# A transformer block: diagonal score blocks computed in both forms and cut by GpSimd after the exponential

### Which function is being tuned?

```python
def attn(x, W_q, W_k, W_v, W_o, W_down_kv, W_up_k, W_up_v):   # x: 8 x 512 x 128
    q = x @ W_q
    latent_kv = (x @ W_k + x @ W_v) @ W_down_kv
    k_rec, v_rec = latent_kv @ W_up_k, latent_kv @ W_up_v     # 16 heads of 8
    scores = einsum('bhqd,bhkd->bhqk', q, k_rec) / sqrt(128)
    scores = scores * exp(-0.01 * abs(t[:, None] - t[None, :]))
    return (softmax(scores) @ v_rec) @ W_o
def ffn(x, w_gate, w_up, w_down):                            # int weights / 127
    return (silu(x @ w_gate.T) * (x @ w_up.T)) @ w_down.T    # hidden size 384
x = x + layernorm(attn(layernorm(x), ...))
x = x + layernorm(ffn(layernorm(x), ...))
```

### Which lines change?

A phase gets 40 slots: each head pair goes through five steps for its four key tiles. Step s fills queries from tile s on with form A of key tile s, and queries before tile s with form B of key tile s-1. So each diagonal block is computed in both forms, in two different steps, with the maximum rows in it. After the exponential GpSimd sets the half of each diagonal block that the form isn't right for to zero (`affine_select`), and the weighted sum of a step takes both key tiles. DVE's correction and the shift matmuls go. The probabilities get eight buffers and the weighted sum trails by four slots in place of two. GpSimd applies the normalisations in place of ACT. DVE multiplies q and k by the decay straight from PSUM, and does the gate product; ACT's copies of q, k and gate go. The slots of the other jobs move.

```diff
-SLOTS = 2 * T * NG
+STEPS = T + 1
+SLOTS = 2 * STEPS * NG
-LEAD = 12
+LEAD = 15
+MAX_STEPS = (0, 1, 2, 3, None, 4, 5, 6, 7, None)
+RING = 8
...
             def scores(n):
-                if kt < T - 1:
+                if step < T:
                     for e in range(2):
                         rows = side(e, ALL_ROWS)
-                        pe.matmul(score[:, n % 2, e, after], k_op[par][rows, KEY_A, h, keys],
-                                  q_op[par][rows, FORM_A, h, after], start=True, stop=True, skip_group_check=True)
-                if kt > 0:
+                        mm = pe.matmul(score[:, n % 2, e, after], k_op[par][rows, KEY_A, h, P * step:P * step + P],
+                                       q_op[par][rows, FORM_A, h, after], start=True, stop=True, skip_group_check=True)
+                if step > 0:
                     for e in range(2):
                         rows = side(e, ALL_ROWS)
-                        pe.matmul(score[:, n % 2, e, before], k_op[par][rows, KEY_B, h, keys],
-                                  q_op[par][rows, FORM_B, h, before], start=True, stop=True, skip_group_check=True)
-                for e in range(2):
-                    rows = side(e, ROWS)
-                    mm = pe.matmul(score[:, n % 2, e, keys], k_op[par][rows, KEY_A, h, keys],
-                                   q_op[par][rows, FORM_A, h, keys], start=True, stop=False, skip_group_check=True)
+                        mm = pe.matmul(score[:, n % 2, e, before], k_op[par][rows, KEY_B, h, P * step - P:P * step],
+                                       q_op[par][rows, FORM_B, h, before], start=True, stop=True, skip_group_check=True)
                 mm.then_inc(score_ready, 1)
-
-            def shift(n):
...
             def weighted(n):
-                pe.wait_ge(exp_done, SLOTS * p + n + 2)
+                pe.wait_ge(selected, SLOTS * p + n + 2)
...
+                if step < T:
+                    for i in range(HG):
+                        mm = pe.matmul(o_acc[32 * i:32 * i + 32, after], v[:, step, g * HG + i, :],
+                                       probs[:, (n + i // 2) % RING, i % 2, after], start=step == 0, stop=False,
+                                       skip_group_check=True)
+                if step > 0:
+                    for i in range(HG):
+                        mm = pe.matmul(o_acc[32 * i:32 * i + 32, before], v[:, step - 1, g * HG + i, :],
+                                       probs[:, (n + i // 2) % RING, i % 2, before], start=False, stop=step == T,
+                                       skip_group_check=True)
...
-                elif att and n % 2 == 0:
-                    weighted(n - 2)
+                if n % 2 == 0 and (post if n < 4 else att):
+                    weighted(n - 4)
...
-                    act.wait_ge(shifted, SLOTS * p + n + 1)
-                    wait(act, pv_done, SLOTS // 2 * p + n // 2 - 1)
-                    nc.scalar.activation(probs[:, n % 4], score[:, n % 2], ACT.Exp,
+                    act.wait_ge(score_ready, SLOTS * p + n + 1)
+                    wait(act, pv_done, SLOTS // 2 * p + n // 2 - RING // 2 + 1)
+                    nc.scalar.activation(probs[:, n % RING], score[:, n % 2], ACT.Exp,
                                          scale=SCORE_SCALE).then_inc(exp_done, 1)
...
-            def fix(n):
-
-                kt = n % GS // 2
-                dve.wait_ge(score_ready, SLOTS * p + n + 1)
-                block_ = score[:, n % 2, :, P * kt:P * kt + P]
-                nc.vector.tensor_tensor(block_, block_, fix_key[:, None, :].broadcast_to([P, 2, P]),
-                                        ALU.mult).then_inc(fixed, 1)
...
+                    elif kind in ("q", "k"):
+                        f = slice(0, 2) if kind == "q" else slice(2, 4)
+                        dve.wait_ge(job_done, number)
+                        wait(dve, part3_ready, 2 * j)
+                        nc.vector.tensor_tensor(forms[:, f, :], work[:, None, :].broadcast_to([P, 2, S]), grow[:],
+                                                ALU.mult).then_inc(job_read, 1)
+                    elif kind == "gate":
                         dve.wait_ge(tanh_ready, J * (p - 1) + i + 1)
...
+            def norm_apply(src, dst, which, tiles=range(T)):
+
+                for t in tiles:
+                    ins = nc.gpsimd.tensor_scalar(dst[:, t, :], src[:, t, :], moments[which][:, t, 0:1],
+                                                  rstd[which][:, t:t + 1], ALU.subtract, ALU.mult)
+                    if t % 2:
+                        ins.then_inc(normed[which], 1)
+
+            def select(n):
+
+                step = n % GS // 2
+                wait_alone(pool, "pool", exp_done, SLOTS * p + n + 1)
+                if step < T:
+                    block_ = probs[:, n % RING, :, P * step:P * step + P]
+                    ins = nc.gpsimd.affine_select(out=block_, in_=block_, compare_op=ALU.is_ge, fill=0.0, base=0,
+                                                  pattern=[[0, 2], [1, P]], channel_multiplier=-1)
+                if step > 0:
+                    block_ = probs[:, n % RING, :, P * step - P:P * step]
+                    ins = nc.gpsimd.affine_select(out=block_, in_=block_, compare_op=ALU.is_gt, fill=0.0, base=0,
+                                                  pattern=[[0, 2], [-1, P]], channel_multiplier=1)
+                ins.then_inc(selected, 1)
 
             for n in range(SLOTS):
+                if att:
+                    select(n)
```

More of the change, by code:

```diff
@@ L51 @@
 FORM_A, FORM_B, KEY_A, KEY_B = 0, 1, 1, 0
[L54 to L64, removed]
-LEAD = 12
+PRE = ((8, "xT", 0), (10, "q", 0), (12, "k", 0))
+NEXT = ((5, "v", 0), (33.5, "maxT", 4))
+ATT = ((3.5, "maxT", 1), (13.5, "maxT", 2), (23.5, "maxT", 3), (14, "oT", 0), (24, "oT", 1), (35, "oT", 2))
+POST = ((4, "oT", 3), (6, "aT", 0), (7, "y", 0), (16, "x1T", 0), (18, "gate", 0), (20, "up", 0),
+        (21, "gate", 1), (23, "up", 1), (25, "gate", 2), (27, "up", 2),
+        (29, "down", 0), (30, "down", 1), (31, "down", 2), (32, "down", 3))
+SPLIT_STEPS = ((13, "rest", 0, 0), (14, "rest", 0, 1), (16, "rest", 1, 0), (17, "rest", 1, 1),
+               (18, "third", 0, 0), (19, "third", 0, 1), (20, "third", 1, 0), (21, "third", 1, 1))
+SPLIT_STEPS_0 = ((12, "rest", 0), (14, "third", 0), (15, "rest", 1), (17, "third", 1))
+LEAD = 15
 MAX_TILES = 2
+MAX_STEPS = (0, 1, 2, 3, None, 4, 5, 6, 7, None)
+RING = 8
 def started(n):
@@ L107, in max_tiles @@
 def max_tiles(p, n):
-    g, first = (n + LEAD) // GS, (n + LEAD) % GS * MAX_TILES
+    g, step = (n + LEAD) // GS, MAX_STEPS[(n + LEAD) % GS]
     _, nxt, att, _ = runs(p)
-    if not (nxt if g >= NG else att):
+    if step is None or not (nxt if g >= NG else att):
         return g, ()
-    return g, range(first, first + MAX_TILES)
+    return g, range(MAX_TILES * step, MAX_TILES * step + MAX_TILES)
 def wait(eng, sem, n):
@@ L211, in sandwich @@
         ones_set, op_ones, v_zeroed, v_set = sem("ones_set"), sem("op_ones"), sem("v_zeroed"), sem("v_set")
[L212 removed]
         job_done, job_read = sem("job_done"), sem("job_read")
[L215 removed]
+        part1_ready, rest1_ready = sem("part1_ready"), sem("rest1_ready")
         part2_ready, part3_ready = sem("part2_ready"), sem("part3_ready")
         root_ready = [sem(f"root_ready_{n}") for n in ("x", "y", "x1", "f")]
[L218 removed]
         normed = [sem(f"normed_{n}") for n in ("x", "y", "x1", "f")]
[L220 removed]
+        tanh_ready = sem("tanh_ready")
         ln_step = [sem(f"ln_step_{n}") for n in ("x", "y", "x1", "f")]
@@ L277, in side, with split @@
             return slice(HALF * e, HALF * e + rows)
[L279 to L287, removed]
+        def split(eng, ops, j, step, half, forms_of):
+            f = slice(forms_of.start, forms_of.stop)
+            last = f.stop == 2 * half + 2
+            if step == "rest":
                 eng.wait_ge(part1_ready, 2 * j + half + 1)
-                ops.tensor_tensor(forms[:, f, :], forms[:, f, :], parts[:, 0, f, :], ALU.subtract).then_inc(rest1_ready, 1)
+                ins = ops.tensor_tensor(forms[:, f, :], forms[:, f, :], parts[:, 0, f, :], ALU.subtract)
+                if last:
+                    ins.then_inc(rest1_ready, 1)
             else:
                 eng.wait_ge(part2_ready, 2 * j + half + 1)
-                ops.tensor_tensor(parts[:, 2, f, :], forms[:, f, :], parts[:, 1, f, :], ALU.subtract).then_inc(part3_ready, 1)
+                ins = ops.tensor_tensor(parts[:, 2, f, :], forms[:, f, :], parts[:, 1, f, :], ALU.subtract)
+                if last:
+                    ins.then_inc(part3_ready, 1)
         def sync_phase(sp, p, par):
@@ L409, in scores @@
                 h = 2 * g + pair
[L410 to L412 removed]
+                after, before = slice(P * step, S), slice(0, P * step)
+                if step < T:
                     for e in range(2):
                         rows = side(e, ALL_ROWS)
[L415 to L417 removed]
```

(83 more changed lines are left out.)

91 lines of the change are left out of this document (28 added, 63 removed).

### What did one profiled run look like?

One profiled execution on the slowest core, in us unless ns is written; L12 is line 12 of the kernel. 1 busy time (PEld: TensorE's weight loads), 2 busy tenths in 40 slices (PEclk: granted clock), 3 DMA queues, 4 the chain that ended last, 5 costly groups with the idle time before them and its releaser, 6 DMA issues.

```text
span 692.6 us, 13489 instructions
## 1 busy us (share of the span) xinstructions
PE 552.7 (80%) x4048; PEld 228.7 (33%) x4048; DVE 525.4 (76%) x1783; ACT 423.7 (61%) x590; POOL 222.7 (32%) x242
## 2 busy tenths in 40 slices
PE   3137887887998879987887878988998899889825
PEld 1111433242343324432343323442344234323322
DVE  1449887896879768887886767996788889887434
ACT  3240675577747685677655685676756675667722
POOL 4000153016703373216712274125702231223120
PEclk9995799999999999999998999997999899989957
DMA  3695525352225325442324325161324320000000
GB/s 79 208 185 171 131 57 155 90 124 48 93 94 124 62 49 185 89 99 49 111 91 111 62 47 185 51 137 33 105 96 111 62 48 3 19 16 2 18 15 15
DMA packets 55502, 59.39 MB, mean 86 GB/s; under 512 B 7753, under 2 KB 42697, under 8 KB 55433
## 3 DMA queue, kind: packets, MB, share of 16 engines
q1 hardware_dynamic: 54872, 56.69, 31.9%
q0 software_dynamic: 560, 1.84, 0.9%
HBM read 30.26 MB, written 27.26 MB: 83 GB/s over the span
## 4 chain that ended last, share of the span: by engine, by line
PE 44%; DVE 21%; POOL 8%; issue 8%; ACT 8%; SPq 7%; DMA 2%; DVEq 1%; ACTq 0%; POOLq 0%
PE o_acc L459 12%; DVE max_junk L739 9%; PE rowscore L449 9%; SPq L321 4%; PE work L484 3%; PE work L521 3%; DVE stats L700 3%; PE work L525 3%; SPq L307 3%; PE score L415 3%; ACT probs L603 2%; PE work L500 2%; POOL forms L285 2%; PE score L435 2%; DMA q_op<-neg_max 2%
## 5 line engine op out<-in xcount | busy, mean ns | idle before, releaser
L739 DVE CUSTOM_DVE_ANT_0 max_junk<-rowscore,fix_row 128x512 bf16<-128x512 f32 x512 | 336.1, 684 | 66.3 <-PE rowscore L449 62.4
L603 ACT ACTIVATE probs<-score 128x1024 f32<-128x1024 f32 x256 | 261.5, 1021 | 165.9 <-PE score L435 164.8
L449 PE MATMUL rowscore<-k_op,q_op 48*128 48x512 bf16 x512 | 156.0, 416 | 42.9 <-DVE row_max L739 40.3
L459 PE MATMUL o_acc<-probs,v_op 128*32 128x512 f32 x960 | 142.0, 666 | 0.0
L729 DVE TENSOR_TENSOR score<-score,fix_key 128x256 f32<-128x256 f32 x256 | 109.1, 426 | 16.1 <-PE score L424 16.0
L449 PEld LDWEIGHTS rowscore<-k_op,q_op 48*128 48x128 bf16 x512 | 38.6, 94 | 208.9 <-DVE row_max L739 145.8
L857 POOL TENSOR_TENSOR rstd<-rstd,minus_half 128x4 f32<-128x4 f32 x32 | 32.6, 1017 | 170.8 <-DVE rstd L722 170.8
L415 PE MATMUL score<-q_op,k_op 51*128 51x256 bf16 (+2 forms) x384 | 63.3, 293 | 20.4 <-ACT probs L603 9.7
L435 PE MATMUL score<-q_op,shift_rows 51*128 51x128 bf16 x512 | 64.7, 228 | 8.5 <-DVE score L729 8.5
L420 PE MATMUL score<-q_op,k_op 51*128 51x256 bf16 (+2 forms) x384 | 62.3, 281 | 11.6 <-ACT probs L603 11.4
L867 POOL CAST neg_max<-max_rest 16x128 bf16<-16x128 f32 x32 | 9.0, 280 | 190.8 <-DVE max_rest L762 190.8
(11 more groups left out here) (118 smaller groups left out, 643.2 us busy)
## 6 DMA issues: line engine op xcount, KB each, us to landing
qk_rows<-parts SPq DMA_DIRECT2D x32, 384.0 KB, 3.2
q_op<-qk_rows SPq DMA_DIRECT2D x64, 192.0 KB, 3.9
k_op<-qk_rows SPq DMA_DIRECT2D x64, 192.0 KB, 4.8
qk_rows<-parts SPq DMA_DIRECT2D x32, 256.0 KB, 3.3
qk_rows<-parts SPq DMA_DIRECT2D x32, 128.0 KB, 3.1
q_op<-neg_max SPq DMA_DIRECT2D x192, 4.0 KB
x_in<-L_attn_x SPq DMA_DIRECT2D x8, 256.0 KB, 2.8
x_res<-L_attn_x SPq DMA_DIRECT2D x8, 256.0 KB, 4.8
```

Source lines behind the costliest of these rows:

```text
L449: pe.matmul(rowscore[:, e, :], q_op[batch][rows, FORM_A, h, P * qt:P * qt + P], k_op[batch][rows, KEY_A, h, :], start=True, stop=True).the ...
L459: mm = pe.matmul(o_acc[32 * i:32 * i + 32, :], v_op[par][:, kt, g * HG + i, :], probs[:, (n + i // 2) % 4, i % 2, :], start=kt == 0, stop= ...
L603: nc.scalar.activation(probs[:, n % 4], score[:, n % 2], ACT.Exp, scale=SCORE_SCALE).then_inc(exp_done, 1)
L739: nc.vector.tensor_tensor_reduce(out=max_junk[:, e, :], in0=rowscore[:, e, :], in1=fix_row[:, first:first + S], scale=1.0, scalar=-3.0e38, ...
```

### What were the times without the change?

| | before |
|---|---|
| time, median of three runs | 701.38 us |
| time of the profiled execution | 694.29 us |
| its span | 692.6 us |
| PE (TensorE matmul) busy | 552.7 us, 80% |
| DVE (VectorE) busy | 525.4 us, 76% |
| ACT (ScalarE) busy | 423.7 us, 61% |
| POOL (GpSimd) busy | 222.7 us, 32% |
| chain of waits: PE, DVE, POOL, issue, ACT | 44%, 21%, 8%, 8%, 8% |

### What was predicted before the run?

The array was taken to set the pace at about 77 us per batch of 32; 77 + 3 (added PE work) - 5 (idle gone) = 75 us, about 15 us under the profiled 694 us: 684 us, between 655 and 716.

### Faster or slower?

The kernel now needs 18.3% more time.

The kernel after takes 825.12 us (median of four runs, 823.31 to 831.05) against 701.74 us: a ratio of 1.183, 95% interval 1.177 to 1.189. The forecast was 684 us, at most 716. The profiled execution took 831.05 us, its span is 829.4 us; the profiled one before lies 7 us under its median and this one 6 us over, so the spans differ by 136.8 us where the medians differ by 123.4 us. Medians and ratios leave out runs more than 1.5% above the fastest of their kernel.

What follows compares the result with a forecast made beforehand.

Steps and rivals of the forecast that it cites:

- 5 of the 10 us of PE idle per batch: Waiting of the array in attention: 5 of its 10 us idle per batch were taken as gone.
- the round trip to DVE: From the array to DVE and back in every slot: forecast to go; 6.9 us idle before the shift in 410 us.
- a lighter DVE: DVE's work per batch: forecast to fall by 9 us and so free the row scores earlier.
- The forecast of array time: PE's work per batch of attention: forecast to rise by 3 us net.
- Weighted sums: On PE, per batch: four more at 1.19 us each and 12 sets in two pieces, some 6.5 us added.
- scores and shift: On PE, per batch: 8 more score fills add 4.4 us; the shift matmuls' 8 us go.
- The slower case: GpSimd, in order, holds selects behind normalisations and splits; array stands before weighted sums: about 730 us; chance of slower 0.23.
- The select: On GpSimd: 64 added per batch, estimated at 0.5 us each from 0.291 us for half their size.
- about 6 us: Normalisations moved to GpSimd: their forecast time there per batch.
- Exponentials: On ACT: 8 more per batch at 1.021 us each, leaving ACT within 2.5 us of what it was.
- the forms and gate products on DVE: Work moved to DVE: forecast to add 4.5 us per batch.
- eight more slots: Per batch of attention: priced as 8 more exponentials of 1.021 us and 8 more score fills of about 0.55 us.

### Why was the prediction wrong?

**The main cause.** Ahead of a batch's attention TensorE computes row scores, DVE takes their row maxima, and TensorE transposes these. The new order puts waits in front of TensorE, whose loop sets the pace, and the clock falls behind them. A batch now has 40 slots for 32, and a slot takes nearly what it took (2.23 us against 2.29 us), because what DVE and the array were spared per slot comes back as idle array (78.9 to 137.3 us in the stretch of attention) and as a mean granted clock of 0.85 in place of 0.93. Two waits were isolated: without GpSimd's selects the kernel takes 780.7 us in place of 825.1 us, with the transposes of the row maxima one slot later 787.6 us, with both 750.8 us. That is about three fifths of the 123 us; the rest is not isolated.

**What failed first: the forecast that 5 of the 10 us of PE idle per batch would go.** The reasoning was that the round trip to DVE goes and a lighter DVE frees the row scores earlier. The first half came true: the wait before the shift matmuls (8.5 us in the whole span) went, and those before the scores fell from 32.0 to 21.7 us, together 2.3 us per batch. The second half failed: DVE did get lighter, 525.4 to 475.2 us, but the array's waits for row maxima rose from 40.3 us (all before the row scores) to 104.8 us (64.2 before the row scores, 40.6 before the transposes), and 16 us of waits for the selects were added. Idle time rose by 58.5 us over eight batches, 7 us each, where a fall of 5 us was forecast. Less busy does not mean earlier: what decides is what stands in DVE's queue ahead of the maximum that the array waits for. In the trace these are statistics, a form (q or k times the decay) of 1.21 us that had been GpSimd's, and an operation held up by GpSimd. The slot after a group's last maxima has no row scores any more, which puts the transpose, which needs those maxima, next in the array's order. The wait before the transposes is the five steps' doing: 58.0 us with the five steps alone, 2.1 us with the changes of engine alone. The wait before the row scores grows with either: 57.6 and 68.3 us, against 42.9 us before.

**What failed second: the clock was taken as given.** The forecast of array time, 3 us more per batch, was of the right size as work. Weighted sums went from 152.3 us (two lines, 142.0 and 10.3 us) to 224.8 us, 9.1 us per batch where 6.5 were forecast; scores and shift from 259.8 us to 212.7 us, 5.9 us less per batch where 3.6 less were forecast; net 3.2 us, with the lower clock in it. Yet all of the array's busy time in the stretch rose by 67.5 us, 8.4 us per batch. As an estimate from the windows: about 82 us ran at 1.2 GHz before and about 213 us after; at the array's share of busy time there (87% and 81%) and half speed, low clock lengthened its work by some 35 us before and 86 us after. Those 51 us leave 17 us of work, 2 us per batch; without the selects, at nearly the clock of before (0.92 against 0.93), the array is busy 38 us longer than before, 4.7 us per batch. That stalls alone do this is shown by the kernel before with three idle copies of 1 us on ACT in three slots of each batch: the same matmuls, 34 us more idle, 36 us more busy, clock 0.93 to 0.86, 762.1 us in place of 702.3 us. The Trainium skill has the two levels in "TensorE: Matmul & The Clock Gate", section "What's actually happening": the default state is throttled and activity releases the throttle. The trace agrees: the stretches right before and after a wait of 3.17 us show 1.00 and 0.50. A wait of 1.52 us earlier in the same trace left the clock at 1.00, so not each wait is paid twice.

**The slower case was seen and undersized.** The prediction's way to a slower end was that GpSimd, in order, holds selects behind normalisations, so that the array stands before the weighted sums: about 730 us. That wait is there, 16 us, and taking the selects away saves 44 us. It missed two things: that GpSimd's lateness also reaches the array through DVE (in the wait of 3.17 us shown by the trace, DVE had stood 0.76 us for GpSimd's sum and then lost 0.94 us in an operation beside GpSimd's, both ahead of the maxima; without the selects the waits before the transposes are 6 us shorter in all, 40.6 in place of 46.6 us), and that a stall can be paid again in clock.

**Sizes.** The select was estimated at 0.5 us and takes 0.406 us. A normalised tile takes 0.795 us on GpSimd against 0.484 us on ACT; "about 6 us" per batch, for which no row gave a price on GpSimd, were 12.7 us. Exponentials (1.03 us) and the forms and gate products on DVE (two of 1.22 and three of 0.69 us, 4.5 us per batch) were as forecast.

**The extra slots.** The forecast priced eight more slots by their work alone, and that price was not wrong, but it isn't what is lost: with the fifth step cut to 16 queries the kernel still takes 791.2 us, 34 us less; without the selects the same cut saves 5 us, with the array's idle time before the row scores up from 66.1 to 80.1 us and its mean clock at 0.82 in place of 0.92.

**The parts of the change.** The five steps alone, with the old engines, take 852.0 us; the changes of engine alone, with the old steps, 728.1 us. So the five steps are the loss, and the changes of engine, bad by themselves, save 27 us when the selects are there, most likely by relieving GpSimd: with the old engines DVE stands 42.3 us for GpSimd's gate products.

**What stays open.** About 50 us remain without selects and with later transposes. The changes of engine (about 25 us alone) are likely part of it, and with them the row scores' wait for DVE, 66.1 us without the selects and 68.3 us with the changes of engine alone, against 42.9 us before; neither was undone in that kernel. The number of slots, with its hand-offs between engines, was the same in every run of the five steps, so its share is open too. That the clock falls when the fifth step's work goes stands beside the longer wait before the row scores; whether that wait is the cause was not tried.

### What carries over to other kernels?

Price a new wait of the engine that sets the pace by its place in that engine's order, not by the busy share of the engine it waits for; look at what stands in the other queue ahead of the awaited result. A stall of TensorE can cost twice its length: where the page's clock row shows dips behind waits, count the array's time at 1.2 GHz as part of the price. When a step is added that removes work elsewhere, ask first whether the loop's pace per step will fall, since the count of steps surely rises.

### What did the hardware show that was not expected?

- Taking work from the array did not shorten it: with the fifth step cut and no selects, PE's busy time in the stretch of attention stayed at 545.9 us (543.8 us with the full step), the mean clock falling from 0.92 to 0.82 and the idle time before the row scores rising from 66.1 to 80.1 us.
- DVE's addition on 128 x 4 elements, 0.16 us each time before, took 1.11 us when it started 0.08 us after a GpSimd operation of 1.16 us, and ended 0.03 us after it. Line L722 of the kernel before and L657 of the kernel after (count: minimum, median, maximum in ns):

```profile
L722 DVE TENSOR_SCALAR rstd<-moments x32: 160/161/164, 7.3 to 686.9; 128x4 f32<-128x4 f32 x32
```

```profile
L657 DVE TENSOR_SCALAR rstd<-moments x32: 170/170/1114, 7.2 to 822.7; 128x4 f32<-128x4 f32 x32
```

Without the selects no such operation took more than 0.171 us, and the transpose behind it waited 1.99 us in place of 3.17 us. The Trainium skill, "SBUF — State Buffer", section "Who interferes with whom", says that DVE in some modes shares a pair of ports with GpSimd and that "Whoever issues first gets the shared pair for the whole instruction; the other **fully blocks** (not throttle)." The trace agrees with the 1.11 us; which mode the operation ran in, no run here shows.
- GpSimd's `tensor_scalar` on 128 x 128 took 0.795 us and its `affine_select` on 128 x 256 only 0.406 us: twice the elements in half the time.
